# Another order of the row maxima, casts and projections in the first attention of a two-layer AdaLN kernel

## The chip, the cores and the metric

The kernel runs on one core of one Trainium2 chip, in one launch. The metric is the device time of the launch in microseconds. TensorE is called PE here, VectorE DVE or VectorE, ScalarE ACT, GpSimd POOL, and SyncE (which issues the DMAs) SP.

## The reference, cut to what matters

Two layers, each with an attention and a feed-forward block, each block modulated by a shift, a scale and a gate from a conditioning vector. Batch 4, 1024 tokens, width 128. The change lies in the attention of the first layer, which is causal and has 16 heads of 64:

```python
qkv = jnp.einsum('bse,ehd->bshd', x, w_qkv)
q, k, v = jnp.split(qkv, 3, axis=-1)
logits = jnp.einsum('bqhd,bkhd->bhqk', q, k) / jnp.sqrt(64)
logits = jnp.where(tril_mask, logits, neg)
probs = jax.nn.softmax(logits, axis=-1)
out = jnp.einsum('bhqk,bkhd->bqhd', probs, v)
return jnp.einsum('bshd,hde->bse', out, w_out)
```

The feed-forward of the first layer routes the top eighth of the tokens through a small attention and an MLP. The second layer is a full attention over the 1024 tokens with 16 heads of 8, and a top-2 mixture of 8 experts.

## The kernel before

All engines run lists written out by hand, ordered among themselves by semaphores. The first attention takes two heads at a time: 8 pairs for each of 4 batch elements, numbered n = 0 to 31. The maximum of each row of logits is found first, from bf16 copies of queries and keys, and then the logits are computed once more in fp32 with keys on the partitions, with the negated row maximum added by a matmul, so that the exponential can be taken straight out of PSUM.

PSUM is used as four pairs of banks (`banks[0]` to `banks[3]`); a pair holds a 128 x 512 tile for each of the two heads. Bank 4 gathers the product with the values, bank 5 serves the side steps, banks 6 and 7 (pair 3) serve the projections, the values, the rows of maxima and also the tiles of maxima.

For each pair of heads n:

- `project(n, 0)` and `project(n, 1)`: queries and keys, by PE into banks 6 and 7. ScalarE copies the queries out (`queries`), VectorE the keys (`keys`). `project_v`: the values, copied out by ScalarE (`values`). POOL casts queries and keys to bf16 (`cast_queries`, `cast_keys`); both have to be there before a maximum of that pair.
- Twelve maxima, `max_item(n, m)` on PE and `row_max(n, m)` on VectorE. `MAX_TILES` gives tile of queries and half of keys, and `max_pair` the PSUM pair. After the maxima of a half, VectorE's `final_max` makes `max_cols`, PE's `max_to_row` turns it into a row in bank 6 or 7, and ScalarE copies that to `m_row`.
- Twelve score tiles, `st_item(n, m)`, in PSUM pair 1 (m even) or 0 (m odd), an exponential of each on ScalarE (`exp_item`) into one of four ring slots or `p_sum`, a product with the values (`pv_item`) and, on POOL, `add_up`, which adds the tile to `p_sum`. A ring slot is free again when both have read it. Item 4 starts the second half of the queries, and the adds that follow it wait for product 4.
- `contexts` (VectorE copies the products out), `sums` (the denominators, by PE), `invert`, `normalise` (POOL).

The work is software pipelined over pairs. `double(n, i, steps)`, i = 0 to 5, issues on PE some maxima (of pair n for i = 0, otherwise of pair n + 1), scores 2i + 2 and 2i + 3, and products 2i and 2i + 1. In i = 0 it also issues `max_to_row(n, 1)` and `project(n + 1, 0)`, in i = 1 `project(n + 1, 1)` and `project_v(n + 1)`, in i = 4 `max_to_row(n + 1, 0)`. Each double holds two slots for side steps (`SLOT_STEPS`): the feed-forward of the element before, layer norms and the like, which run from PE to VectorE or ScalarE and back. Batch element 0 has few of them, the others about one a slot. The last pair of elements 1 to 3 (`LEAD_PAIRS`) is issued by `lead_pair`, together with the start of the second attention; the first pair of elements 0, 2 and 3 (`FIRST_PAIRS`) has its maxima ahead, by `first_pair`.

The order of maxima and scores within a double is `ORDER_IN`. A maximum in pair 3 waits until the one before it in that pair is reduced. Maxima 2, 5 and 8 (`LOW_PAIR`) go to pair 0, behind the exponential that last read it, and scores 9, 11 and 1 (`BEHIND_MAX`), which use pair 0 next, wait for their reduction.

Of the kernel before, what the change touches and what calls it, by code (L numbers as in the profile page):

```python
# [41 lines left out]
MAX_TILES = [(0, 0), (1, 0), (4, 1), (3, 0), (2, 0), (5, 1), (4, 0), (6, 1), (5, 0), (6, 0), (7, 0), (7, 1)]  # L42
# [7 lines left out]
SUMS_AT = 1  # L50
ROWS0_IN = 4
ORDER_IN = {0: ("max 10", "first", "second", "max 11"), 1: ("first", "second"), 2: ("first", "max 0", "second", "max 1"),
            3: ("max 2", "max 3", "first", "second", "max 4"), 4: ("max 5", "max 6", "first", "second", "max 7"), 5: ("max 8", "first", "max 9", "second")}
MAX_IN = {i: [int(what[4:]) for what in order if what[:3] == "max"] for i, order in ORDER_IN.items()}
LEAD_MAX_AT = {0: 10, 1: 11}
LEAD_ROWS1_AT = 2
FIRST_MAX = 10
ROW_BANK = (6, 7)
LOW_PAIR = {2: 8, 5: 10, 8: NI}
BEHIND_MAX = {1: 9, 9: 3, 11: 6}  # L60
# [4 lines left out]
def max_pair(n, m):  # L65

    if n in FIRST_PAIRS and m < FIRST_MAX:
        return 0 if m % 2 == 0 else 3
    return 0 if m in LOW_PAIR else 3

# [248 lines left out]
def adaln_kernel(nc, i, out):  # L319
# [5 lines left out]
    with ExitStack() as ctx:  # L325
# [480 lines left out]
        def _(pool):  # L806
# [55 lines left out]
            def first_attention(a):  # L862
                for p in range(NP):
                    n = NP * a + p
                    nxt = n + 1 < PAIRS and (p + 1 < NP or a == 0)
                    for m in range(NI):
                        if nxt and m == 2:
                            cast_queries(n + 1)
                        if nxt and m == 4:
                            cast_keys(n + 1)  # L870
                        add_up(n, m)
# [39 lines left out]
        def _(pe):  # L911
# [42 lines left out]
            def max_item(n, m):  # L954
# [11 lines left out]
                elif m in LOW_PAIR:  # L966
                    pe.wait_ge(sem("expd"), NI * (n - 1) + LOW_PAIR[m])
                elif m == 0:
                    pe.wait_ge(sem("v_evac"), 2 * n + 2)
                elif m == 9:  # L970
                    pe.wait_ge(sem("mrow_evac"), 2 * n + 1)
                else:
                    pe.wait_ge(sem("row_max"), NI * n + (m - 1 if m - 1 in LOW_PAIR else m))
# [10 lines left out]
            def max_to_row(n, c):  # L984

                pe.wait_ge(sem("neg_max"), 2 * n + c + 1)
                pe.wait_ge(sem("row_max"), NI * n + (NI if c else 6 if n in FIRST_PAIRS else 8))
# [4 lines left out]
            def st_item(n, m):  # L992
# [5 lines left out]
                if n in FIRST_PAIRS and m == 0:  # L998
                    if n:
# [3 lines left out]
                elif m in BEHIND_MAX:  # L1003
                    pe.wait_ge(sem("row_max"), NI * (n if m == 1 else n + 1) + BEHIND_MAX[m])
# [462 lines left out]
            def double(n, i, steps):  # L1467
                a, p = divmod(n, NP)
                for what in ORDER_IN[i]:
                    if what[:3] == "max":  # L1470
                        max_item(n if i == 0 else n + 1, int(what[4:]))
                    elif i + 1 < DOUBLES:
# [1144 lines left out]
```

## Time and profile before

| | |
|---|---|
| median of 3 runs | 2650.28 us (2643.85 to 2653.33) |
| the profiled execution | 2653.33 us, span 2651.5 us |
| mean granted clock of PE | 0.933 |
| busy: PE, VectorE, ScalarE, POOL | 2118.6, 1587.0, 1267.8, 877.6 us |

The span is from the first to the last instruction of the profiled execution. A busy share is an average over stages; first attentions lie at about 50 to 400, 400 to 700, 950 to 1300 and 1590 to 1950 us.

### The profile page before, as it was taken

The page shows a single profiled execution, that of the slowest core. Times are in us where ns is not written, and L with a number is a line of the kernel's source. Part 1 is how long each engine was busy: PE and PEld are TensorE (multiplying, and loading weights), DVE is VectorE, ACT ScalarE, POOL GpSimd, SP SyncE. Part 2 cuts the span into 40 slices and gives each one's busy share as a digit, 9 for nine tenths or more (in the row PEclk, how much of TensorE's full clock was granted, in tenths as well). Part 3 has the DMA queues.
Part 4 walks back from the last instruction along what each step waited for, and adds up shares of the span by engine and source line. Part 5 has one row for each costly group of instructions (what it writes and reads, how often), then busy time and mean ns, then how long its engine had stood idle before and what let it go on. Part 6 is the DMA issues. An engine that isn't in the chain of part 4 may idle for free.

```text
span 2651.5 us, 39915 instructions
## 1 busy us (share of the span) xinstructions
PE 2118.6 (80%) x14789; PEld 897.2 (34%) x14789; DVE 1587.0 (60%) x2754; ACT 1267.8 (48%) x2281; POOL 877.6 (33%) x938
## 2 busy tenths in 40 slices
PE   3989998888677788997868778899777687767776
PEld 2434454444221143444312124444431233122122
DVE  3544446555768556555676746654576777687732
ACT  1334333343258743342347774344326465657873
POOL 0656664553500034453511103554352100001203
PEclk9999999999999898989979999999988898899998
DMA  3000010000110010010210000000021100200000
GB/s 81 15 23 15 21 47 12 23 28 28 44 41 17 1 31 12 18 31 15 68 41 21 13 4 28 21 15 28 12 65 41 49 1 17 75 22 3 5 3 8
DMA packets 81199, 69.14 MB, mean 26 GB/s; under 512 B 46672, under 2 KB 62800, under 8 KB 80496
## 3 DMA queue, kind: packets, MB, share of 16 engines
q1 hardware_dynamic: 81008, 66.60, 9.0%
q8 instruction: 119, 1.95, 0.3%
q14 instruction: 72, 0.59, 0.1%
HBM read 57.58 MB, written 8.98 MB: 25 GB/s over the span
## 4 chain that ended last, share of the span: by engine, by line
PE 55%; DVE 24%; ACT 8%; issue 6%; POOL 4%; SPq 2%; DMA 0%; ACTq 0%; POOLq 0%; DVEq 0%
PE banks L913 52%; DVE pmax L2448 5%; DVE part_max L2046 4%; ACT ring L1837 3%; POOL p_sum L852 2%; POOL p_sum L854 2%; ACT room L1644 2%; ACT p_sum L1837 1%; DVE tmp L1940 1%; PE banks L1065 1%; SPq L702 1%; DVE room L1940 1%; DVE room L2198 1%; DVE x_b L1940 1%; DVE stats L2004 1%
## 5 line engine op out<-in xcount | busy, mean ns | idle before, releaser
L2448 DVE TENSOR_REDUCE pmax<-banks 128x2 f32<-128x1024 f32 x512 | 609.5, 1222 | 198.0 <-PE banks L913 195.0
L913 PE MATMUL banks<-qT,kT 64*128 64x512 f32 (+4 forms) x2048 | 449.8, 503 | 142.2 <-DVE part_max L2046 52.4
L913 PE MATMUL banks<-ring,v 128*9 128x512 f32 (+4 forms) x2816 | 543.4, 581 | 0.0
L2046 DVE TENSOR_REDUCE part_max<-banks 128x2 f32<-128x1024 f32 (+3 forms) x384 | 361.2, 956 | 290.3 <-PE banks L913 289.2
L852 POOL TENSOR_TENSOR p_sum<-p_sum,ring 128x512 f32<-128x512 f32 (+3 forms) x320 | 310.4, 970 | 606.2 <-PE banks L913 511.1
L1837 ACT ACTIVATE ring<-banks 128x512 f32<-128x512 f32 x768 | 416.4, 596 | 126.7 <-PE banks L913 123.8
L1603 ACT ACTIVATE ring<-banks 128x1024 f32<-128x1024 f32 (+3 forms) x320 | 239.5, 767 | 452.0 <-PE banks L913 406.3
L854 POOL TENSOR_TENSOR p_sum<-p_sum,ring 128x512 f32<-128x512 f32 (+3 forms) x320 | 310.9, 971 | 25.1
L885 POOL TENSOR_TENSOR room<-room 128x512 f32<-128x512 f32 x32 | 40.6, 1270 | 667.7 <-ACT room L1644 667.7
L913 PE MATMUL banks<-oT 64*128 64x512 bf16 x1024 | 187.7, 402 | 92.0 <-ACT ring L1837 39.3
L913 PEld LDWEIGHTS banks<-qT,kT 64*128 64x128 f32 (+1 forms) x2048 | 156.2, 171 | 292.0 <-DVE pmax L2448 80.8
L913 PE MATMUL banks<-p_sum,v 128*9 128x512 f32 (+1 forms) x768 | 217.5, 637 | 3.4 <-DVE oT L2067 3.2
L913 PEld LDWEIGHTS banks<-ring,v 128*9 128x9 f32 (+1 forms) x2816 | 112.7, 114 | 225.9 <-issue 145.6
L1837 ACT ACTIVATE p_sum<-banks 128x512 f32<-128x512 f32 x256 | 139.1, 596 | 96.1 <-PE banks L913 96.0
L913 PE MATMUL banks<-k_bf,q_bf 64*128 64x512 bf16 (+3 forms) x768 | 130.7, 343 | 28.6 <-DVE part_max L2046 26.9
L913 PEld LDWEIGHTS banks<-oT 64*128 64x128 bf16 x1024 | 42.8, 95 | 304.0 <-ACT ring L1837 157.8
L830 POOL CAST q_bf<-qT 128x512 bf16<-128x512 f32 x64 | 39.4, 616 | 318.8 <-ACT qT L1561 318.8
L913 PE MATMUL banks<-kT,qT 64*128 64x512 bf16 x512 | 103.0, 399 | 40.9 <-ACT ring L1837 26.1
L913 PE MATMUL banks<-hT,w_qk 128*128 128x512 f32 x256 | 129.3, 627 | 2.4 <-issue 0.9
L913 PE MATMUL banks<-m_row,ones_bf 64*128 64x512 bf16 (+3 forms) x768 | 130.2, 334 | 0.0
L2041 DVE COPY kT<-banks 128x512 f32<-128x512 f32 x64 | 43.8, 691 | 116.7 <-PE banks L913 112.1
L860 POOL TENSOR_TENSOR oT<-oT,inv_bc 128x1024 f32<-128x1024 f32 x32 | 75.4, 2356 | 88.5 <-DMA inv_bc<-softmax_inverses 88.5
(277 smaller groups left out, 2613.5 us busy)
## 6 DMA issues: line engine op xcount, KB each, us to landing
inv_bc<-softmax_inverses SPq DMA_DIRECT2D x64, 256.0 KB, 3.9
w_qk<-in_L_attn_w_qkv SPq DMA_DIRECT2D x64, 64.0 KB, 2.1
low<-in_L_ffn_attention_mask SPq DMA_DIRECT2D x4, 1024.0 KB, 5.9
stage<-rope_constants SPq DMA_DIRECT2D x4, 1024.0 KB, 4.8
x_b<-in_L_attn_x SPq DMA_DIRECT2D x4, 512.0 KB, 4.5
w_v<-in_L_attn_w_qkv SPq DMA_DIRECT2D x32, 64.0 KB, 2.1
stage<-in_L_ffn_w SPq DMA_DIRECT2D x8, 256.0 KB, 6.2
out<-x_b SPq DMA_DIRECT2D x16, 128.0 KB, 1.8
```

The lines of the kernel that those rows point to most:

```text
L852: pool.tensor_tensor(sv[:, 0, :], sv[:, 0, :], ring0[SLOT[m]][:, 0, 0:HALF - lo], ALU.add).then_inc(sem("added0"), 1)
L854: pool.tensor_tensor(sv[:, 1, :], sv[:, 1, :], ring0[SLOT[m]][:, 1, 0:HALF - lo], ALU.add).then_inc(sem("added"), 1)
L860: pool.tensor_tensor(ov, ov, inv_bc[:, :], ALU.mult).then_inc(sem("o_norm"), 1)
L885: pool.tensor_tensor(pv[:, 0:4, :], pv[:, 0:4, :], pv[:, 4:8, :], ALU.add).then_inc(sem("halved"), 1)
L913: return pe.matmul(dst, lhsT, rhs, start=start, stop=stop)
L1603: act.activation(dst, banks[st_pair(n, m)][:, :, lo:HALF], ACT.Exp, scale=SCALE0).then_inc(sem("expd"), 1)
L1644: ins = act.activation(prod[:, t % 4, e, :], side[:, (e % 4) * D:(e % 4 + 1) * D], ACT.Identity, bias=bias, scale=coef[:, t, e:e + 1])
L1837: act.activation(ring1[n % 8], bank[ST1_BANK[n % 3]][:, :], ACT.Exp, scale=SCALE).then_inc(sem("expd1"), 1)
L1940: return dve.tensor_tensor(dst, a, b_, op)
L2041: dve.tensor_copy(kT[n % 2][:, c * HALF:(c + 1) * HALF], bank[6 + c][:, :]).then_inc(sem("k_evac"), 1)
L2046: dve.reduce_max(part_max[:, :, t, c], banks[max_pair(n, m)][:, :, 0:w], AX).then_inc(sem("row_max"), 1)
L2448: dve.reduce_max(pmax1[:, :, g, t, c], banks[(0, 3)[USE1["max", m, b] % 2]][:, :, :], AX).then_inc(sem("row_max1"), 1)
```

## The change

It replaces the order of maxima, scores and projections in the doubles of the first attention. All maxima of a plain pair go to PSUM pair 3, three in each of doubles 3, 4, 5 (pair n + 1) and 0 (pair n), each followed by a score where there is one; none in double 2. Maxima 9 to 11 are now those of the pair's own double 0. `MAX_TILES` is in another order. `project(n + 1, 1)` is issued behind the products of double 1, `project_v` behind those of double 2. POOL casts the queries ahead of item 4 and the keys behind the add of item 5. In a lead pair maximum 10 alone goes to pair 0. The waits follow.

```diff
@@ -39,7 +39,7 @@
 RSQRT_MAGIC = float(0x5F3759DF)
 
 
-MAX_TILES = [(0, 0), (1, 0), (4, 1), (3, 0), (2, 0), (5, 1), (4, 0), (6, 1), (5, 0), (6, 0), (7, 0), (7, 1)]
+MAX_TILES = [(1, 0), (0, 0), (3, 0), (2, 0), (4, 1), (4, 0), (6, 1), (5, 1), (5, 0), (6, 0), (7, 0), (7, 1)]
 MAX_ITEMS = [(t, c, min(HALF, (t + 1) * P - c * HALF)) for t, c in MAX_TILES]
 EXP_ITEMS = [(c, j, max(0, j * P - c * HALF)) for c, order in enumerate([(0, 3, 1, 2), (0, 1, 2, 3, 4, 7, 5, 6)]) for j in order]
 NI = len(EXP_ITEMS)
@@ -48,16 +48,16 @@
 
 DOUBLES = NI // 2
 SUMS_AT = 1
+PROJECT_IN = {0: 0, 1: 1}
+VALUES_IN = 2
 ROWS0_IN = 4
-ORDER_IN = {0: ("max 10", "first", "second", "max 11"), 1: ("first", "second"), 2: ("first", "max 0", "second", "max 1"),
-            3: ("max 2", "max 3", "first", "second", "max 4"), 4: ("max 5", "max 6", "first", "second", "max 7"), 5: ("max 8", "first", "max 9", "second")}
-MAX_IN = {i: [int(what[4:]) for what in order if what[:3] == "max"] for i, order in ORDER_IN.items()}
-LEAD_MAX_AT = {0: 10, 1: 11}
+NEXT_MAX_IN = {3: (0, 1, 2), 4: (3, 4, 5), 5: (6, 7, 8)}
+OWN_MAX = (9, 10, 11)
+LEAD_MAX_AT = {0: (9, 10), 1: (11,)}
 LEAD_ROWS1_AT = 2
-FIRST_MAX = 10
+FIRST_MAX = 9
 ROW_BANK = (6, 7)
-LOW_PAIR = {2: 8, 5: 10, 8: NI}
-BEHIND_MAX = {1: 9, 9: 3, 11: 6}
+ROW_BEHIND = (5, 11)
 FIRST_PAIRS = [0] + [NP * a for a in range(2, B)]
 LEAD_PAIRS = [NP * (a + 1) - 1 for a in range(1, B)]
 
@@ -66,7 +66,7 @@
 
     if n in FIRST_PAIRS and m < FIRST_MAX:
         return 0 if m % 2 == 0 else 3
-    return 0 if m in LOW_PAIR else 3
+    return 0 if n in LEAD_PAIRS and m == 10 else 3
 
 
 def st_pair(n, m):
@@ -864,11 +864,11 @@
                     n = NP * a + p
                     nxt = n + 1 < PAIRS and (p + 1 < NP or a == 0)
                     for m in range(NI):
-                        if nxt and m == 2:
+                        if nxt and m == 4:
                             cast_queries(n + 1)
-                        if nxt and m == 4:
+                        add_up(n, m)
+                        if nxt and m == 5:
                             cast_keys(n + 1)
-                        add_up(n, m)
                         if m == 9 and (p or a == 1):
                             normalise(n - 1)
 
@@ -963,14 +963,14 @@
                         pe.wait_ge(sem("mrow_evac"), 2 * n + 1)
                     elif m:
                         pe.wait_ge(sem("row_max"), NI * n + m - 1)
-                elif m in LOW_PAIR:
-                    pe.wait_ge(sem("expd"), NI * (n - 1) + LOW_PAIR[m])
                 elif m == 0:
                     pe.wait_ge(sem("v_evac"), 2 * n + 2)
-                elif m == 9:
+                elif m == 6:
                     pe.wait_ge(sem("mrow_evac"), 2 * n + 1)
+                elif max_pair(n, m) == 0:
+                    pe.wait_ge(sem("expd"), NI * n)
                 else:
-                    pe.wait_ge(sem("row_max"), NI * n + (m - 1 if m - 1 in LOW_PAIR else m))
+                    pe.wait_ge(sem("row_max"), NI * n + m)
                 diag = c == t // 4
                 dst = banks[max_pair(n, m)]
                 for s in range(2):
@@ -984,7 +984,7 @@
             def max_to_row(n, c):
 
                 pe.wait_ge(sem("neg_max"), 2 * n + c + 1)
-                pe.wait_ge(sem("row_max"), NI * n + (NI if c else 6 if n in FIRST_PAIRS else 8))
+                pe.wait_ge(sem("row_max"), NI * n + ROW_BEHIND[c] + 1)
                 for t in range(4):
                     last = mm(bank[ROW_BANK[c]][:, t * P:(t + 1) * P], max_cols[:, 4 * c + t, :], eye_bf[:, :])
                 last.then_inc(sem("mrow_mm"), 1)
@@ -995,13 +995,13 @@
                 c, j, lo = EXP_ITEMS[m]
                 if j == 0:
                     pe.wait_ge(sem("mrow_evac"), 2 * n + c + 1)
-                if n in FIRST_PAIRS and m == 0:
-                    if n:
+                if n in FIRST_PAIRS and m < 2:
+                    if m == 1:
+                        pe.wait_ge(sem("row_max"), NI * n + FIRST_MAX)
+                    elif n:
                         pe.wait_ge(sem("expd1"), NI1 * (n // NP - 1))
                 elif n in LEAD_PAIRS and m:
                     pe.wait_ge(sem("expd"), NI * n + m)
-                elif m in BEHIND_MAX:
-                    pe.wait_ge(sem("row_max"), NI * (n if m == 1 else n + 1) + BEHIND_MAX[m])
                 else:
                     pe.wait_ge(sem("expd"), NI * n + m - 1)
                 diag = j * P >= c * HALF
@@ -1466,27 +1466,27 @@
 
             def double(n, i, steps):
                 a, p = divmod(n, NP)
-                for what in ORDER_IN[i]:
-                    if what[:3] == "max":
-                        max_item(n if i == 0 else n + 1, int(what[4:]))
-                    elif i + 1 < DOUBLES:
-                        st_item(n, 2 * i + (2 if what == "first" else 3))
-                    elif what == "first":
-                        st_item(n + 1, 0)
-                    elif n + 1 not in LEAD_PAIRS:
-                        st_item(n + 1, 1)
+                maxima = [(n, k) for k in OWN_MAX] if i == 0 else [(n + 1, k) for k in NEXT_MAX_IN.get(i, ())]
+                if i + 1 < DOUBLES:
+                    scores = [(n, 2 * i + 2), (n, 2 * i + 3)]
+                else:
+                    scores = [(n + 1, 0), (n + 1, 1)][:1 if n + 1 in LEAD_PAIRS else 2]
+                for r in range(3):
+                    if r < len(maxima):
+                        max_item(*maxima[r])
+                    if r < len(scores):
+                        st_item(*scores[r])
                 for step in SLOT_STEPS[a][p * NI + 2 * i]:
                     side_step(steps, step)
-                if i == 1:
-                    project(n + 1, 1)
                 pv_item(n, 2 * i)
                 pv_item(n, 2 * i + 1)
                 if i == 0:
                     max_to_row(n, 1)
-                    if p == NP - 1:
+                if i in PROJECT_IN:
+                    if p == NP - 1 and PROJECT_IN[i] == 0:
                         read_out(pe, ("lna1", a + 1))
-                    project(n + 1, 0)
-                if i == 1:
+                    project(n + 1, PROJECT_IN[i])
+                if i == VALUES_IN:
                     project_v(n + 1)
                 if i == ROWS0_IN:
                     max_to_row(n + 1, 0)
@@ -1498,8 +1498,8 @@
                 for m in range(NI):
                     if m + 1 < NI:
                         st_item(n, m + 1)
-                    if m in LEAD_MAX_AT:
-                        max_item(n, LEAD_MAX_AT[m])
+                    for k in LEAD_MAX_AT.get(m, ()):
+                        max_item(n, k)
                     if m == LEAD_ROWS1_AT:
                         max_to_row(n, 1)
                     pv_item(n, m)
@@ -1864,8 +1864,9 @@
                     side_step(steps, step)
                 if i == 0:
                     max_rows(n, 1)
+                if PROJECT_IN.get(i) == 0:
                     queries(n + 1)
-                if i == 1:
+                if i == VALUES_IN:
                     values(n + 1)
                 if i == ROWS0_IN:
                     max_rows(n + 1, 0)
@@ -2047,7 +2048,7 @@
 
             def final_max(n, c):
 
-                dve.wait_ge(sem("row_max"), NI * n + (5 if c == 0 else NI))
+                dve.wait_ge(sem("row_max"), NI * n + (4 if c == 0 else NI))
                 if n:
                     dve.wait_ge(sem("mrow_mm"), 2 * n - 1 + c)
                 tiles = slice(4 * c, 4 * c + 4)
@@ -2502,7 +2503,7 @@
                     keys(n)
                 elif k >= 3:
                     row_max(n, k - 3)
-                    if k == 7:
+                    if k == 6:
                         final_max(n, 0)
 
             def side_step(steps, step):
@@ -2518,18 +2519,20 @@
 
             def double(n, i, steps):
                 a, p = divmod(n, NP)
-                of = n if i == 0 else n + 1
-                for k in MAX_IN[i]:
-                    row_max(of, k)
-                    if k == 4:
-                        final_max(of, 0)
-                    if k == NI - 1:
-                        final_max(of, 1)
+                if i == 0:
+                    for k in OWN_MAX:
+                        row_max(n, k)
+                    final_max(n, 1)
+                for k in NEXT_MAX_IN.get(i, ()):
+                    row_max(n + 1, k)
+                    if k == 3:
+                        final_max(n + 1, 0)
                 for step in SLOT_STEPS[a][p * NI + 2 * i]:
                     side_step(steps, step)
                 if i == 1:
+                    contexts(n, 0)
+                if PROJECT_IN.get(i) == 1:
                     keys(n + 1)
-                    contexts(n, 0)
                 if i == 2 and (p or a == 1):
                     invert(n - 1)
                 if i == DOUBLES - 1:
@@ -2540,9 +2543,9 @@
             def lead_pair(n, steps):
                 a, p = divmod(n, NP)
                 for m in range(NI):
-                    if m in LEAD_MAX_AT:
-                        row_max(n, LEAD_MAX_AT[m])
-                        if m == 1:
+                    for k in LEAD_MAX_AT.get(m, ()):
+                        row_max(n, k)
+                        if k == NI - 1:
                             final_max(n, 1)
                     if m == 4:
                         contexts(n, 0)
```

## Rows read from the trace of the kernel before

**Rows 1.** The page: busy time of each engine (part 1), chain that ended last (part 4).
```profile
PE 2118.6 (80%) x14789; PEld 897.2 (34%) x14789; DVE 1587.0 (60%) x2754; ACT 1267.8 (48%) x2281; POOL 877.6 (33%) x938
...
PE 55%; DVE 24%; ACT 8%; issue 6%; POOL 4%; SPq 2%; DMA 0%; ACTq 0%; POOLq 0%; DVEq 0%
```

**Rows 2.** Stretches: a plain pair of element 0, and pairs of element 1.
```profile
core 0: us, PE busy (x) PEld busy (x) DVE busy (x) ACT busy (x) POOL busy (x), PEclk, DMA share, GB/s
...
99.90:134.23 34.33, 31.51 (x248) 14.91 (x249) 16.68 (x35) 13.68 (x19) 23.54 (x26) 1.00 0.09 23
...
410.00:660.00 250.00, 218.98 (x1610) 116.00 (x1609) 149.30 (x293) 94.45 (x163) 123.80 (x129) 0.97 0.09 24
```

**Rows 3.** The page, part 5 (two groups); waits of PE from 67.8 to 402.8 us.
```profile
L913 PE MATMUL banks<-qT,kT 64*128 64x512 f32 (+4 forms) x2048 | 449.8, 503 | 142.2 <-DVE part_max L2046 52.4
...
L913 PE MATMUL banks<-k_bf,q_bf 64*128 64x512 bf16 (+3 forms) x768 | 130.7, 343 | 28.6 <-DVE part_max L2046 26.9
...
PE banks L913 <- ACT ring L1603: 10.3, 5, 2.2
```

**Rows 4.** VectorE's groups by shape: the reductions into `part_max`.
```profile
L2046 DVE TENSOR_REDUCE part_max<-banks 128x2 f32<-128x1024 f32 x192 | 233.7, 1221 | 95.1 <-PE banks L913 94.2
...
L2046 DVE TENSOR_REDUCE part_max<-banks 128x2 f32<-128x768 f32 x64 | 61.4, 959 | 44.4 <-PE banks L913 44.4
...
L2046 DVE TENSOR_REDUCE part_max<-banks 128x2 f32<-128x512 f32 x64 | 44.2, 691 | 58.3 <-PE banks L913 58.2
...
L2046 DVE TENSOR_REDUCE part_max<-banks 128x2 f32<-128x256 f32 x64 | 27.0, 422 | 92.5 <-PE banks L913 92.3
```

**Rows 5.** Timeline, 118 to 136 us, three engines: start, busy us, what.
```profile
120.84 1.82 DVE L2046 TENSOR_REDUCE part_max<-banks 128x2 f32<-128x512 f32 x2 [1.02 <-PE banks L913]
...
122.81 0.34 PE L913 MATMUL banks<-k_bf,q_bf 64*128 64x384 bf16 x2 [0.17 <-DVE part_max L2046]
...
124.75 0.39 PE L913 MATMUL banks<-k_bf,q_bf 64*128 64x512 bf16 x2
...
124.85 0.60 ACT L1561 ACTIVATE m_row<-banks 128x512 bf16<-128x512 f32 x1 [1.49 <-PE banks L913]
...
125.18 1.23 DVE L2046 TENSOR_REDUCE part_max<-banks 128x2 f32<-128x1024 f32 x1 [0.93 <-PE banks L913]
...
125.50 1.13 PE L913 MATMUL banks<-qT,kT 64*128 64x512 f32 x4 [0.36 <-ACT m_row L1561]
```

**Rows 6.** Timeline of PE, 494 to 497 us: max 10, scores 2 and 3, max 11.
```profile
494.34 0.39 PE L913 MATMUL banks<-k_bf,q_bf 64*128 64x512 bf16 x2
...
494.57 0.81 PE L913 MATMUL banks<-qT,kT 64*128 64x384 f32 x4
...
495.49 0.65 PE L913 MATMUL banks<-qT,kT 64*128 64x256 f32 x4
...
496.19 0.38 PE L913 MATMUL banks<-k_bf,q_bf 64*128 64x512 bf16 x2
```

**Rows 7.** Timeline, 107 to 115 us, three engines: key cast, values, product 4, add.
```profile
107.35 0.61 POOL L840 CAST k_bf<-kT 128x512 bf16<-128x512 f32 x1 [0.15 <-DVE kT L2041]
...
108.50 2.05 PE L913 MATMUL banks<-w_v,hT 128*128 128x128 f32 x16
...
110.59 0.60 ACT L1561 ACTIVATE v<-banks 128x512 f32<-128x512 f32 x1 [0.30 <-PE banks L913]
...
113.27 1.08 PE L913 MATMUL banks<-p_sum,v 128*64 128x512 f32 x4
...
114.51 1.27 POOL L852 TENSOR_TENSOR p_sum<-p_sum,ring 128x512 f32<-128x512 f32 x1 [5.69 <-PE banks L913]
```

**Rows 8.** Timeline of PE, 478.88 us: score 11 of a pair with side steps.
```profile
478.88 1.23 PE L913 MATMUL banks<-qT,kT 64*128 64x256 f32 x4 [4.90 <-DVE part_max L2046]
```

**Rows 9.** A stretch of the second attention, columns as in rows 2.
```profile
792.00:858.00 66.00, 52.17 (x414) 14.16 (x413) 54.46 (x63) 50.89 (x92) 0.00 (x0) 1.00 0.06 17
```

## The prediction

> **What bounds the kernel now.** I read the page first: TensorE (PE) is busy for 80% of the span and carries most of the chain that ended last; VectorE (DVE) is the second link, and GpSimd (POOL) a small one [rows 1]. Then I cut the span into stretches. The change touches only the first attention of each batch element, 32 head pairs, of which 29 run in "doubles" and three in `lead_pair`. In one plain pair of batch element 0, 34.33 us from one `max_to_row` to the next, PE is busy for 31.51 us, VectorE for 16.68 and POOL for 23.54 [rows 2]. In batch elements 1 to 3 side steps are mixed in; the stretch from 410 us on has a little over five pairs in 250 us, PE 219 of it busy [rows 2]. So PE sets the pace of a pair, and what a new order is worth is what it adds to or takes from PE's idle time; its work does not change.
>
> Next the costliest groups with the idle time ahead of them: the scores (group qT, kT, which also holds matmuls of the second attention) waited 52.4 us for the reductions into `part_max`, the maxima (k_bf, q_bf) 26.9 us [rows 3]. Both waits exist because a PSUM pair is handed back only when VectorE has read it. In the plain pairs of element 0 there is one more wait, for an exponential that itself waits for a ring slot that POOL frees: 10.3 us in five waits [rows 3].
>
> **The change part by part.** Instructions on every engine are the same in number and size; only their order, the PSUM pair of maxima 2, 5 and 8, and the waits change.
>
> *One pair instead of two for the maxima.* Before, maxima 2, 5, 8 go to pair 0, so a matmul can fill one pair while VectorE reads the other. After, all twelve go through pair 3 (but for number 10 of the three lead pairs), so each one must wait for the reduction of the last. One trip is: PE start to reduction start 0.43 us (124.75 to 125.18), the reduction, and 0.15 us back to PE (122.66, the end of the two reductions from 120.84, to 122.81) [rows 5]. Reductions take 1.22, 0.96, 0.69 and 0.42 us for widths of 512, 384, 256 and 128 [rows 4]. So a trip is 1.81, 1.55, 1.27 and 1.0 us. Its cover is what PE issues between two maxima: the maximum itself (0.23 us, 494.34 to 494.57) and a score tile. Score 2 takes 0.92 us (494.57 to 495.49), score 3 0.70 us [rows 6]; other scores I scale from these: 1.3 for a full tile with mask, 0.5 for 128 columns.
>
> Double 0 now holds maxima 9, 10, 11, all 512 wide. From 9 to 10: 1.81 - 0.23 - 0.92 = 0.66 us of idle PE. From 10 to 11: 1.81 - 0.23 - 0.70 = 0.88. Before there were two maxima here with both scores between them, whose 1.85 us covered the trip. 1.54 us in 29 pairs is 44.7 us, the largest term.
>
> Double 5: max 6 waits until `m_row` is evacuated, as score 0 did. Before, max 8 filled 0.22 us of that wait (PE from 124.75, score 0 from 125.50 [rows 5]); now nothing does. From 7 to 8: 1.27 - 0.31 - 0.48 = 0.48. In element 0, where no side step lies between, 8 to 9 adds 1.81 - 0.23 - 1.23 = 0.35. Together 0.70 x 29 + 0.35 x 8 = 23 us.
>
> Double 4: 3 to 4 gives 1.55 - 0.30 - 0.92 = 0.33, 4 to 5 gives 0.07; the 0.17 us ahead of old max 7 [rows 5] goes; in element 0 `max_to_row` waits 0.36 for max 5. About 10 us.
>
> Double 3: 1 to 2 gives 1.0 - 0.62 = 0.35 us. Against it goes a wait ahead of old max 4, which I put at 0.3 us as the mean over its pairs. The two cancel but for 1 us.
>
> *Values later.* `project_v` moves from behind the value products of double 1 to behind those of double 2, straight ahead of max 0, which needs bank 7 back. PE is through with it at about 110.5, ScalarE's copy runs from 110.59 to 111.19 [rows 7], and PE follows such a copy 0.05 us later (125.45 to 125.50 [rows 5]): 0.76 us idle with nothing else to issue. A PE side step of slot 5 would hide it; element 0 has almost none, the others in about half their pairs: 18 x 0.76 = 14 us. The key cast is late by the same amount, not more: POOL's first add starts 1.24 us after product 4 starts (113.27 to 114.51), two halves take 2.7 and the cast 0.6, against 1.9 of products and 2.0 of `project_v` on PE [rows 7]. If POOL were late there, max 0 and all behind it on PE would wait.
>
> *Keys and casts.* `project(n + 1, 1)` behind products 2 and 3 costs nothing; PE keeps its work. `contexts` ahead of `keys` on VectorE is right, since the products now come first. `project_v` no longer stands behind VectorE's key copy; I give 1 us for that.
>
> *Gains.* Product 4 comes about 2.5 us earlier (`project_v` and two maxima no longer ahead of it), so POOL's train of adds starts earlier, by more than the 1.3 us that the key casts inside it cost. With PE itself slower the exponential 1 is no longer late: the 10.3 us of [rows 3] go. Scores 9, 11 and 1 no longer wait for reductions. But VectorE's lateness stays: at 478.88 PE stood 4.90 us because reduction 5 was queued behind a long side step [rows 8]; in the new order PE stands at max 4 behind reduction 3, in the same queue, for the same time. Where PE waits for VectorE anyway, the trips just ahead of it are free, and the reductions of max 0 and 1 no longer sit between VectorE and its side step. I count some 22 such places (52.4 us of waits at a mean of 2.4) and credit 1.6 us each, 35 us: 1.1 for the two reductions, 0.5 for trips.
>
> *Lead and first pairs:* one maximum moves into double 0 or step 0; under 2 us together, left at nothing with 0 to 3 as its bounds.
>
> The sum: 44.7 + 23 + 10 + 1 + 14 = 93 us; minus 10 for POOL, 1 for the keys, 35 where VectorE is late: +47, so I take +46. The profiled execution took 2653.33 us with a span of 2651.5 and is the slowest of three with a median of 2650.28. 2653.3 + 46 = 2699.
>
> The Trainium skill's page "Perfetto Trace Analysis", section Matmuls, says independent matmul groups should rotate through PSUM banks so that the evacuation of one overlaps the next one's matmuls. It speaks against this change, and the trip of 1.81 us in [rows 4, 5] is what it would price; by it alone, with no credit, the sum is the 93 us above.
>
> **Bounds.** Nothing in the trace shows the new order. Upper: no credit for lateness, +81, 2734. Lower: only double 0's trips in the plain half of the pairs count and the rest hides, about +15, 2668.
>
> **The rivals.**
>
> *Absorbed.* Pairs of elements 1 to 3 are held by the chain of side steps from PE to VectorE and back. If each PE delay there only shortens a wait behind VectorE, 21 of 29 pairs lose next to nothing: 8 pairs x 2.2 us = 18, less half, time 2662. For it: 52.4 us of waits that are not trips [rows 3]. Against: the trips of double 0 come after VectorE has caught up.
>
> *Faster.* The scores are freed from the reductions. If PE can issue scores, products and side work while VectorE is late, and VectorE catches up before the next maximum, the 52.4 us go, the 10.3 go, and of the 93 us of trips a third stays: 31 - 63 = -32, time 2621. It decides from the point where the maximum that takes the place of the freed score is itself not in the queue behind the side step. Against it: VectorE runs in order, and in each of doubles 3 to 5 the second maximum needs a reduction behind the same step.
>
> *The clock falls.* The granted clock was 0.97 from 410 us on [rows 2]. If more short waits took it to 0.93, another 8% of the time would run at 1.2 GHz and lose half its work: 0.04 x 36 x 29 = 42 us more, 2741. Against it: a stretch with PE busy for only 52.17 of 66 us, full of short waits, had clock 1.00 [rows 9]; the new waits are under 1 us each.
>
> The Trainium skill's "TensorE: Matmul & The Clock Gate", section on psum-queue depth-cycling, names this: micro-idles between groups that cycle through PSUM make the clock oscillate. By it the clock rival holds; [rows 9] do not bear it out.
>
> *Nothing changes* is not open: the order differs in every pair.
>
> **How the numbers follow.** My forecast 0.60 (2675 to 2725), absorbed 0.15 (2655 to 2672), the clock 0.10, faster 0.12, within 0.3% (8 us, about what this measurement can tell) for other reasons 0.03. From 2657 to 2738 lies all of the first, two thirds of the second and half of the third, with margins 0.77; I take 2655 to 2740. Slower by over 0.3%: 0.60 + 0.10 + 0.10 of the absorbed case = 0.80; same 0.08; faster 0.12.
>
> **What would show it.** In the profile after: a plain pair of element 0 at about 36.5 us; waits of PE for `part_max` ahead of k_bf, q_bf matmuls up from 26.9 to 80 or more and those ahead of qT, kT scores near nothing; the ring wait of 2.2 us gone; in each double 0 two waits of 0.7 and 0.9 us; before max 0 a wait of 0.8 for the value copy; VectorE's and POOL's busy time unchanged. I am wrong if the waits ahead of maxima stay under 50 us, or if waits behind VectorE's side steps shrink by more than 35.

## The result and the profile after

The changed kernel takes 2691.45 us (median of 4 runs, 2690.79 to 2692.15), the kernel before 2648.76 us (median of 4 runs); the ratio is 1.0162, 95% interval 1.0142 to 1.0181. That is 42.7 us slower, where +46 was forecast. (The forecast of 2699 us added the 46 to 2653.3 us, the slowest execution of the kernel before.) The profiled execution of the changed kernel has a span of 2693.9 us, 42.4 more than before; it took 2695.66 us, 4.2 above the median, so stretches read from its trace are good to a few microseconds only.

The page after, part 1 (busy time), part 4 (chain) and the two groups of part 5 that answer to [rows 1] and [rows 3]:

```profile
PE 2123.6 (79%) x14785; PEld 901.8 (33%) x14789; DVE 1580.4 (59%) x2754; ACT 1270.2 (47%) x2281; POOL 869.4 (32%) x938
...
PE 58%; DVE 24%; ACT 9%; issue 6%; SPq 1%; POOL 1%; DMA 0%; ACTq 0%; POOLq 0%; DVEq 0%
...
L913 PE MATMUL banks<-qT,kT 64*128 64x512 f32 (+4 forms) x2048 | 449.9, 501 | 69.1 <-DVE pmax L2449 40.9
...
L913 PE MATMUL banks<-k_bf,q_bf 64*128 64x512 bf16 (+3 forms) x768 | 136.6, 346 | 154.5 <-DVE part_max L2047 118.3
```

Busy times are those of before within 10 us on every engine. The idle time has moved and grown: ahead of the maxima (k_bf, q_bf) PE waited 118.3 us for `part_max` in place of 26.9; ahead of the scores (qT, kT) that wait is no longer the largest, and what is left, 40.9 us for `pmax`, belongs to the second attention. VectorE's reductions of `part_max` carry 7% of the chain.

A plain pair of element 0 now takes 36.24 us (from `max_to_row` at 104.33 to the next at 140.57) in place of 34.33. The timeline after, some of its rows from 117 to 139 us on three engines (start, busy us, what, idle before and its releaser):

```profile
117.15 2.05 PE L913 MATMUL banks<-w_v,hT 128*128 128x128 f32 x16
...
119.24 0.60 ACT L1561 ACTIVATE v<-banks 128x512 f32<-128x512 f32 x1 [0.30 <-PE banks L913]
...
119.98 0.28 PE L913 MATMUL banks<-k_bf,q_bf 64*128 64x256 bf16 x2 [0.78 <-ACT v L1561]
...
129.47 0.60 ACT L1561 ACTIVATE m_row<-banks 128x512 bf16<-128x512 f32 x1 [1.49 <-PE banks L913]
...
130.22 0.34 PE L913 MATMUL banks<-k_bf,q_bf 64*128 64x384 bf16 x2 [0.78 <-ACT m_row L1561]
...
133.08 0.39 PE L913 MATMUL banks<-k_bf,q_bf 64*128 64x512 bf16 x2 [0.43 <-DVE part_max L2047]
...
134.75 0.69 DVE L2068 COPY oT<-banks 128x512 f32<-128x512 f32 x1
...
134.89 0.39 PE L913 MATMUL banks<-k_bf,q_bf 64*128 64x512 bf16 x2 [0.18 <-DVE part_max L2047]
...
136.72 0.39 PE L913 MATMUL banks<-k_bf,q_bf 64*128 64x512 bf16 x2 [0.52 <-DVE part_max L2047]
...
138.53 0.39 PE L913 MATMUL banks<-k_bf,q_bf 64*128 64x512 bf16 x2 [0.76 <-DVE part_max L2047]
```

Max 0 (119.98) stands 0.78 us for the copy of the values, max 6 (130.22) 0.78 us for `m_row`, max 8 (133.08) 0.43, and the three maxima of double 0 (134.89, 136.72, 138.53) 0.18, 0.52 and 0.76 us, each for the reduction of the one before. From start to start the three lie 1.83 and 1.81 us apart: that is the trip of 1.81 us of the prediction. The context copy (134.75) shares VectorE with them. The wait of 1.40 to 2.2 us for an exponential ahead of score 3 is gone.

By batch element, from the first row of maxima to the last (busy time of each engine, then the granted clock), before:

```profile
core 0: us, PE busy (x) PEld busy (x) DVE busy (x) ACT busy (x) POOL busy (x), PEclk, DMA share, GB/s
...
55.83:402.63 346.80, 313.24 (x2430) 157.33 (x2432) 159.32 (x227) 128.71 (x178) 209.77 (x224) 0.97 0.09 23
...
402.63:696.18 293.55, 251.94 (x1848) 130.38 (x1844) 183.50 (x374) 108.44 (x181) 146.99 (x153) 0.95 0.10 28
...
944.90:1300.82 355.92, 309.25 (x2206) 156.92 (x2206) 208.47 (x376) 129.54 (x213) 170.92 (x177) 0.93 0.10 28
...
1591.65:1945.66 354.01, 307.77 (x2206) 155.88 (x2206) 208.19 (x376) 129.53 (x213) 171.32 (x177) 0.93 0.09 27
```

and after:

```profile
54.73:420.05 365.32, 316.53 (x2434) 158.87 (x2434) 159.75 (x228) 129.56 (x178) 207.93 (x224) 0.98 0.09 22
...
420.05:728.93 308.88, 259.46 (x1849) 134.05 (x1848) 181.35 (x375) 109.30 (x181) 145.82 (x153) 0.94 0.10 27
...
976.97:1341.56 364.59, 308.94 (x2222) 157.48 (x2218) 206.36 (x376) 131.39 (x215) 169.50 (x177) 0.95 0.10 28
...
1627.31:1990.46 363.15, 308.47 (x2222) 157.55 (x2218) 206.08 (x376) 131.40 (x215) 168.71 (x177) 0.95 0.09 27
```

The four stretches grow by 18.5, 15.3, 8.7 and 9.1 us, 51.7 in all; the stages between and behind them, whose code is nearly the same, give 9.3 back (the rest of the span, 1301.2 us before and 1292.0 after). Elements 2 and 3 lose half of what element 0 does. In them PE's granted clock is 0.95 in place of 0.93. In element 1 it is 0.94 in place of 0.95, and half of what that element loses is no idle time: PE is busy 7.5 us longer with as many matmuls.

### The profile page after: what moved, and what is told of

It is laid out like the page before. It is cut to its first block, busy times and chain, and to the rows that moved or that the text cites. A ratio compares the mean times of both kernels' runs of the same rounds, so it can differ in the third digit from the quotient of the medians.

```text
span 2693.9 us, 39899 instructions
## 1 busy us (share of the span) xinstructions
PE 2123.6 (79%) x14785; PEld 901.8 (33%) x14789; DVE 1580.4 (59%) x2754; ACT 1270.2 (47%) x2281; POOL 869.4 (32%) x938
## 4 chain that ended last, share of the span: by engine, by line
PE 58%; DVE 24%; ACT 9%; issue 6%; SPq 1%; POOL 1%; DMA 0%; ACTq 0%; POOLq 0%; DVEq 0%
PE banks L913 56%; DVE part_max L2047 7%; DVE pmax L2449 5%; ACT ring L1837 3%; ACT room L1644 1%; ACT p_sum L1837 1%; PE banks L1065 1%; DVE h L2017 1%; DVE tmp L1941 1%; DVE room L1941 1%; DVE stats L2005 1%; PE banks L1415 1%; DVE room L2199 1%; DVE pick L2204 1%; DVE x_b L1941 1%
## 5 line engine op out<-in xcount | busy, mean ns | idle before, releaser
L2047 DVE TENSOR_REDUCE part_max<-banks 128x2 f32<-128x1024 f32 (+3 forms) x384 | 367.4, 958 | 333.1 <-PE banks L913 332.0
L913 PE MATMUL banks<-ring,v 128*9 128x512 f32 (+4 forms) x2816 | 537.4, 575 | 0.0
L913 PE MATMUL banks<-qT,kT 64*128 64x512 f32 (+4 forms) x2048 | 449.9, 501 | 69.1 <-DVE pmax L2449 40.9
L913 PE MATMUL banks<-k_bf,q_bf 64*128 64x512 bf16 (+3 forms) x768 | 136.6, 346 | 154.5 <-DVE part_max L2047 118.3
L913 PEld LDWEIGHTS banks<-k_bf,q_bf 64*128 64x128 bf16 x768 | 45.9, 94 | 221.4 <-issue 216.7
L2068 DVE COPY oT<-banks 128x512 f32<-128x512 f32 x64 | 44.1, 690 | 114.2 <-PE banks L913 110.5
```

What stands on the lines that cost most here:

```text
L913: return pe.matmul(dst, lhsT, rhs, start=start, stop=stop)
L2047: dve.reduce_max(part_max[:, :, t, c], banks[max_pair(n, m)][:, :, 0:w], AX).then_inc(sem("row_max"), 1)
L2068: dve.tensor_copy(oT[n % OSLOTS][:, c * HALF:(c + 1) * HALF], bank[4][:, :]).then_inc(sem("o_out"), 1)
```

## The experiments

**e1: take away the trips of double 0 alone.** In the changed kernel:

```diff
-                        row_max(n, k)
+                        row_max(n, k, short=k < 11)     # reads [:, :, 0:P]
                     final_max(n, 1)
+                    for r in range(2):
+                        dve.reduce_max(fill_out[:, r, :], ones[:, :].unsqueeze(1).to_broadcast([P, 5, P]), AX)
...
```

> The changed kernel, but in each double 0 the reductions of maxima 9 and 10 read 128 of their 512 columns (so those row maxima leave out three quarters of the columns), and two reductions of a constant tile of about the same length in sum stand behind the last one, so that VectorE's work per pair stays. Theory (a single PSUM pair costs the trip to VectorE and back): the two waits of the trace after, 0.53 and 0.76 us in each of 29 pairs, 37 us in all, go, because a trip of 1.0 us is shorter than the score tile between the maxima; less what was hidden behind VectorE in elements 1 to 3: 2691.5 - 30 = 2661, at least 2654. Rival (absorbed; the pairs of elements 1 to 3 are held by the side steps): only element 0's eight pairs gain, 10 us, 2681. If double 0 has nothing to do with the loss: 2691.

Measured: 2656.6 us, ratio to before 1.0039 (1.0026 to 1.0052): 35 us gone. The two reductions put in take 0.81 us each, what the two shortened ones lost. Timeline of PE, the same three maxima:

```profile
98.52 0.39 PE L914 MATMUL banks<-k_bf,q_bf 64*128 64x512 bf16 x2 [0.18 <-DVE part_max L2048]
...
99.65 0.40 PE L914 MATMUL banks<-k_bf,q_bf 64*128 64x512 bf16 x2
...
100.66 0.39 PE L914 MATMUL banks<-k_bf,q_bf 64*128 64x512 bf16 x2
```

Max 10 (99.65) and max 11 (100.66) follow without a wait, 1.13 and 1.01 us after the one before, and a plain pair falls from 36.2 to 34.7 us, by the 1.5 that was worked out. Eight plain pairs at that price are 12 us of the 35; the other 23 come from the 21 pairs of elements 1 to 3, 1.1 a pair (an estimate from the medians). The stretches of the two profiled executions give 10.3, 13.2, 9.8 and 6.9 us for the four elements, 40.2 in all, but they are of one execution each. So about a quarter of these trips was hidden in elements 1 to 3; the rival that the side steps hold nearly all of them is out.

**e2: the second PSUM pair alone.** In the kernel before:

```diff
-LOW_PAIR = {2: 8, 5: 10, 8: NI}
-BEHIND_MAX = {1: 9, 9: 3, 11: 6}
+LOW_PAIR = {}
+BEHIND_MAX = {}
...
-                elif m == 9:
+                elif m == 8:
                     pe.wait_ge(sem("mrow_evac"), 2 * n + 1)
+                    pe.wait_ge(sem("row_max"), NI * n + m)
...
```

> The kernel before with one thing changed: maxima 2, 5 and 8 go to pair 3 like the others (order, projections and casts as before). Theory (it is the second PSUM pair that was worth the time): in this order 2 and 3, and 5 and 6, stand next to each other, so the trips cost 0.8, 0.95 and 0.3 us in a pair, 2.05 x 29 = 59 us, less the waits of scores 9, 11 and 1 for reductions and what is hidden where VectorE is late: 2650 + 35 = 2685, between 2670 and 2700. Rival (the loss of the changed kernel is from where the maxima, projections and casts stand, and the second pair is worth little): 2650 to 2657.

Measured: 2706.3 us, ratio 1.0225 (1.0211 to 1.0238): 58 us slower than before, more than the whole change and above my range of 2670 to 2700. Timeline of PE, the waits ahead of maxima in one pair of element 0, and the first of them in the next pair (154.82):

```profile
120.46 0.39 PE L913 MATMUL banks<-k_bf,q_bf 64*128 64x512 bf16 x2 [1.53 <-DVE part_max L2049]
...
126.00 0.39 PE L913 MATMUL banks<-k_bf,q_bf 64*128 64x512 bf16 x2 [0.88 <-DVE part_max L2049]
...
130.74 0.39 PE L913 MATMUL banks<-k_bf,q_bf 64*128 64x512 bf16 x2 [0.89 <-ACT m_row L1564]
...
132.54 0.39 PE L913 MATMUL banks<-k_bf,q_bf 64*128 64x512 bf16 x2 [0.22 <-DVE part_max L2049]
...
154.82 0.39 PE L913 MATMUL banks<-k_bf,q_bf 64*128 64x512 bf16 x2 [0.61 <-DVE part_max L2049]
```

The waits are near the prices per pair (0.61, 0.88 and 0.22 us ahead of maxima 3, 6 and 9, expected 0.8, 0.95 and 0.3; the 1.53 at 120.46 has a layer norm's statistics on VectorE ahead of the reduction). But they do not fall where I put them. A plain pair takes 34.36 us (295.49 to 329.85), as long as before: there the trips stand in place of the ring wait of [rows 3]. The loss is in elements 1 to 3: from the first row of maxima of an element to its last, as above but from `max_to_row` on PE, elements 2 and 3 take 16.2 and 20.0 us more, over 2 us a pair. I had credited a good part of it as hidden there. Why it is more than the price is not shown. Against the same single pair in the old order, the rest of the change (distribution, projections and casts) is worth some 15 us.

**e3 and e4: the projections and casts back.** e3 in the changed kernel, cut; e4 is its last hunk alone:

```diff
-VALUES_IN = 2
+VALUES_IN = 1
...
+                if i == 1:
+                    project(n + 1, 1)
                 pv_item(n, 2 * i)
                 pv_item(n, 2 * i + 1)
...
-                        if nxt and m == 4:
+                        if nxt and m == 2:
                             cast_queries(n + 1)
-                        add_up(n, m)
-                        if nxt and m == 5:
+                        if nxt and m == 4:
                             cast_keys(n + 1)
+                        add_up(n, m)
```

> The changed kernel with the projections and casts where they were: the key projection ahead of products 2 and 3, the values behind them in double 1, queries and keys cast ahead of items 2 and 4. Theory: the waits ahead of max 0 go (13 us for the value copy, 5 us for the key cast in the trace after); against that product 4 is 2 us later and the values wait a little for the key copy: 2691.5 - 14 = 2677. Rival (product 4 and with it POOL's adds come too late again, and the ring wait of 2.2 us returns in element 0): 2691.

> The changed kernel with only POOL's casts where they were (queries ahead of item 2, keys ahead of item 4). e3, which had the projections back as well, came out 5 us slower than the changed kernel and not 14 faster. Theory now (the late projections win more, by giving VectorE time, than the wait of 0.78 us for the values costs; the casts are worth little): 2691.5 - 3 = 2688, since in the trace after the key cast ended a wait of 2.4 us in each of elements 2 and 3. Rival (it was the casts that made e3 slow: early casts hold up POOL's adds): 2697.

Measured: e3 2696.7 us (ratio 1.0198, 1.0184 to 1.0213), e4 2689.1 us (1.0158, 1.0141 to 1.0175). The casts are worth nothing that the measurement can tell. With them equal (e3 against e4), the early projections cost 7.6 us; that is both projections together, keys and values. In element 0 they save what I had worked out (a plain pair 35.4 us for 36.2), so the loss is in elements 1 to 3. The wait for the values goes, and PE waits more for `part_max`: over the whole execution 144.1 us in 180 waits in e3, where e4 has 123.9 in 172 (one execution each, that of e3 its slowest). What fits is that the late `project_v` gives VectorE two more microseconds to be through with its side step before max 0 is asked for; no run has that apart.

**e5 and e9: the ring wait of before.** In the kernel before, e5 and (second line) e9:

```diff
-                        if m == 9 and (p or a == 1):
+                        if m == 11 and (p or a == 1):
+                        if m == (11 if p else 9) and (p or a == 1):
                             normalise(n - 1)
```

> The kernel before with normalise(n - 1) on POOL behind the last add of pair n in place of behind the one before the last but one. Theory (the 2.2 us in which PE stood in plain pairs of element 0 is POOL's train of adds, and the 2.36 us of the normalisation lie in it): the five waits of 10.3 us in all go: 2650 - 9 = 2641. Rival (another wait takes their place, such as the row maximum 11 behind its reduction): 2650.

> The kernel before with normalise(n - 1) behind the last add of pair n, but where it was in the first pair of an element. e5 did it everywhere: plain pairs fell from 34.3 to 32.2 us, but in the first pair of element 1 PE waited 6.1 us for POOL's oT in place of 2.2. Theory: the 4 us come back: 2642 - 4 = 2638. Rival (POOL's train is late there anyway): 2642.

Measured: e5 2642.2 us (0.9974, 0.9962 to 0.9986), e9 2636.9 us (0.9958, 0.9945 to 0.9971). A plain pair falls from 34.3 to 32.2 us in e5: the ring wait of [rows 3] was POOL's train of adds, and the normalisation of 2.36 us in it. In e9, which spares the first pair of each element, the later normalisation is worth about 10 us to the kernel before, as much as the prediction credited to the changed one.

**e7 and e8: POOL's adds against VectorE.** From pair 8 on, in both kernels, POOL adds 16 columns of each tile; the denominators leave out the rest:

```diff
+                    wide = HALF - lo if n < NP else 16
-                    pool.tensor_tensor(sv[:, 0, :], sv[:, 0, :], ring0[SLOT[m]][:, 0, 0:HALF - lo], ALU.add).then_inc(sem("added0"), 1)
+                    pool.tensor_tensor(sv[:, 0, 0:wide], sv[:, 0, 0:wide], ring0[SLOT[m]][:, 0, 0:wide], ALU.add).then_inc(sem("added0"), 1)
```

> The kernel before, but from pair 8 on POOL adds 16 columns of each tile in place of all (the denominators leave out the rest). In the trace before, small VectorE instructions of the layer norm's scales take 1.1 to 1.2 us in place of 0.17 while POOL's adds run, and PE waits 8.4 us for them in each of elements 2 and 3 (9.1 in element 1). Theory (VectorE's side steps are held up by POOL's adds): these waits shrink by 5 us each and others with them: 2648 - 20 = 2628. Rival (their lengths have nothing to do with POOL): 2645.

> The same cut of POOL's adds in the changed kernel. In the trace after, two of the three long layer norms run ahead of POOL's adds and take 0.17 us an instruction, so less is to be gained: theory, 2691.5 - 8 = 2683, and the distance between the two kernels grows from 43 to some 55 us, the part that the new order won back by moving VectorE's work away from POOL's. Rival (nothing was won back so): the distance stays 43.

Measured: e7 (before, cut) 2575.4 us, ratio 0.9732 (0.9715 to 0.9749); e8 (after, cut) 2644.7 us, ratio 0.9993 (0.9983 to 1.0003). The page's busy times of e7 and of e8:

```profile
PE 2087.9 (81%) x14789; PEld 882.5 (34%) x14789; DVE 1521.7 (59%) x2754; ACT 1266.8 (49%) x2281; POOL 521.5 (20%) x938
```

```profile
PE 2099.9 (79%) x14789; PEld 893.9 (34%) x14789; DVE 1525.8 (58%) x2754; ACT 1269.8 (48%) x2281; POOL 514.7 (19%) x938
```

VectorE has the same 2754 instructions and is busy 65 us less than before in e7, 55 us less than after in e8. The cut gives 73 us to the old order and 47 to the new one, far more than I expected of both, and the distance between the orders grows from 43 to 69 us. So the old order suffers 26 us more from the full adds than the new one does. Part of these gains is PE's own pace: with the same matmuls it is busy 31 us less in e7 (granted clock 0.949 for 0.933) and 24 us less in e8 (0.949 for 0.939), which leaves 42 and 23 us of idle time, 19 of the 26. Where PE waits for VectorE's layer norms (tile `h`) shows most of that. Waits of PE in the kernel before, then in the changed one (us in all, times, longest):

```profile
PE banks L1065 <- DVE h L2016: 82.4, 13, 9.1
```

```profile
PE banks L1065 <- DVE h L2017: 65.4, 13, 8.3
```

The change took 17 us off them, and the short adds bring both near 60 (63.9 in e7, 59.7 in e8), 18.5 us less in the old order and 5.7 in the new one. The cut takes POOL's own time away too, and no run has that apart; but the waits of PE for the ring in the kernel before lie in element 0 [rows 3], where nothing is cut.

**e6 and e10: late projections with two pairs, and the same with one.** e6 in the changed kernel, cut:

```diff
-NEXT_MAX_IN = {3: (0, 1, 2), 4: (3, 4, 5), 5: (6, 7, 8)}
-OWN_MAX = (9, 10, 11)
+NEXT_MAX_IN = {3: (0, 1, 2), 4: (4, 5, 6), 5: (7, 8, 9)}     # max 3 behind the products of double 3
+OWN_MAX = (10, 11)                                            # one ahead of scores 2 and 3, one behind
+LOW_PAIR = {0: 8, 4: 10, 7: NI}
+BEHIND_MAX = {9: 1, 11: 5}                                    # and score 1 behind max 7
...
-                        add_up(n, m)
-                        if nxt and m == 5:
+                        if nxt and m == 4:
                             cast_keys(n + 1)
-                        if m == 9 and (p or a == 1):
+                        add_up(n, m)
+                        if m == (11 if p else 9) and (p or a == 1):
```

In e10 `LOW_PAIR` and `BEHIND_MAX` are empty and all twelve maxima of a plain pair go to pair 3.

> The changed kernel's late projections with two PSUM pairs for the maxima again: in plain pairs maxima 0, 4 and 7, each first in its double, go to pair 0 and scores 9, 11 and 1 wait for their reductions; four maxima in double 3 (the last behind the products), three in 4 and 5, two in double 0; keys cast ahead of item 4; normalise behind the last add but in the first pair of an element. Waits left in a plain pair of element 0 by the trips: 0.35 + 0.2 + 0.35 + 0.55 + 0.48 + 0.36 + 0.4 = 2.7 us, so 34.0 us a pair against 34.3 before and 36.25 after the change. Theory (late projections are a gain in elements 1 to 3, one pair is the loss): 2640, from 2630 to 2650. Rival (the distribution gains nothing, and three maxima in double 5 cost what they did): 2655.

> e6 with one thing changed: maxima 0, 4 and 7 go to pair 3 like the others. Theory (the second PSUM pair is what the change lost, in any order): about 2.0 us more in each of 29 pairs (max 0 behind the value copy, maxima 3 and 4 next to each other at 1.25, 4 to 5 at 0.33, less the waits of scores), a quarter of it hidden: 2619 + 43 = 2662, from 2650 to 2675. Rival (in the order with late projections the second pair is worth little, and e6 owes its time to the distribution and the normalisation): 2625 to 2635.

Measured: e6 2618.95 us, ratio 0.9895 (0.9878 to 0.9912); e10 2653.0 us, ratio 1.0027 (1.0015 to 1.0038). e6 beats both kernels, by 1.1% and 2.7%. The second pair is worth 34 us in this order, 58 in the old one. Here element 0 shares in it: a plain pair takes 36.2 us in e10. Against e9, which has the same normalisation, the late projections, the casts and the new distribution win 18 us. The page of e6:

```profile
PE 2108.3 (81%) x14789; PEld 886.0 (34%) x14789; DVE 1576.7 (60%) x2754; ACT 1267.4 (48%) x2281; POOL 875.4 (33%) x938
...
L915 PE MATMUL banks<-qT,kT 64*128 64x512 f32 (+4 forms) x2048 | 447.6, 500 | 134.8 <-DVE part_max L2057 59.1
...
L915 PE MATMUL banks<-k_bf,q_bf 64*128 64x512 bf16 (+3 forms) x768 | 132.4, 340 | 31.2 <-DVE part_max L2057 29.8
```

A plain pair takes 34.0 us, as forecast; the time as a whole is 21 us below the 2640 that I expected, and that is in elements 1 to 3.

## Why the prediction was right, and where it was not

*The bound and the mechanism.* PE sets the pace, its work stays, and the loss is idle time ahead of maxima that must wait for the reduction of the one before. It stands in the trace after: 118.3 us for the forecast "80 or more", a plain pair of 36.24 us for "about 36.5", the ring wait gone. Against a plain pair without the ring wait (32.2 us in e5) that is 4.0 us more, and the terms of the prediction for a plain pair (double 0, doubles 5, 4 and 3, values later) add up to 1.54 + 1.05 + 0.59 + 0.05 + 0.76 = 4.0. e2 and e10 show that the second PSUM pair is worth 58 and 34 us.

*Double 0, 44.7 us.* The largest term, and e1 measures it at 35 us. Per plain pair it is 1.5 us, as worked out; some 10 us were hidden in elements 1 to 3. The sum had 0.5 us in 22 places, 11 us, in its credit for that.

*Doubles 5, 4 and 3.* Max 8's wait was put at 0.48 and is 0.43 us; that for `m_row` 0.78 against 0.75. These were not run apart; only the sum for a plain pair above bears them out.

*Values later, +14 us: this step failed.* The wait is there (0.78 us, forecast 0.76), but the step priced only the wait. e3 and e4 show that moving the projections is a gain of 7.6 us as a whole. The step left out what the same move does to the waits for `part_max` (144.1 us with the early projections, 123.9 with the late ones). The term is wrong by 22 us and in sign.

*VectorE late, -35 us: right in sign, too large, and its larger part on grounds that no run bears out.* The 11 us for hidden trips are in e1. The 24 us for two reductions less ahead of the side steps were not run apart. What the runs show is another gain from the new order: PE waits 17 us less for the layer norms, and e7 and e8 put what the new order spares against POOL's adds at up to 26 us. The step named neither POOL nor its contention. If the other terms stand as forecast and the projections at -7.6, the measured 42.7 us leave this credit some 17 us in place of 35 (an estimate). So values later came out some 22 us too high and this credit some 17 too large; the two errors went against each other, and that the total came within 3.3 us of +46 is in part luck.

*The rivals.* Absorbed: out by e1. Faster: the 52.4 us of waits of the scores went, as it said, and came back ahead of the maxima. The clock: over the whole span it went from 0.933 to 0.939, with 171 waits of PE for `part_max` in place of 81; only element 1 has a lower one (0.94 for 0.95, 7.5 us more of PE's busy time), and a fall of 0.04 over all pairs, which this rival needs, did not come. Micro-idles that make the clock oscillate, which the Trainium skill's page "TensorE: Matmul & The Clock Gate" describes in its section "A second HAM failure mode: psum-queue depth-cycling", are not borne out by these clocks. The rule of the Trainium skill's page "Perfetto Trace Analysis", section Matmuls, to rotate through PSUM banks, agrees with e2 and e10, at 58 and 34 us.

## What to carry to other kernels

Price a buffer that is taken away by the trip it leaves bare: start to start with the reader (here 0.43 + 1.22 + 0.15 us) less what the writer issues in between. When an item is moved, price both what it waits for in its new place and whom its own length covers there. And look at which instructions on other engines will run beside each other after the move: in e7, VectorE freed from POOL's full adds (and POOL from its own time) was worth 73 us, more than the whole change.

## What the runs showed that was not expected

VectorE's small instructions wait for POOL's adds. In the kernel before, timeline of VectorE (start, busy us), in the scales of a layer norm, in the stretch of element 2:

```profile
1212.00 1.20 DVE L1986 SCALAR_TENSOR_TENSOR ntmp<-nbits 128x8 f32<-128x8 f32 x1
...
1213.24 0.17 DVE L1940 TENSOR_TENSOR ntmp<-ntmp,nvar 128x8 f32<-128x8 f32 x1
...
1213.44 1.12 DVE L1988 SCALAR_TENSOR_TENSOR rstd<-ntmp,nbits 128x8 f32<-128x8 f32 x1
...
1214.59 0.17 DVE L1986 SCALAR_TENSOR_TENSOR ntmp<-rstd 128x8 f32<-128x8 f32 x1
...
1214.79 1.17 DVE L1940 TENSOR_TENSOR ntmp<-ntmp,nvar 128x8 f32<-128x8 f32 x1
```

and of POOL:

```profile
1211.92 1.26 POOL L852 TENSOR_TENSOR p_sum<-p_sum,ring 128x512 f32<-128x512 f32 x1 [5.69 <-PE banks L913]
...
1213.26 1.27 POOL L854 TENSOR_TENSOR p_sum<-p_sum,ring 128x512 f32<-128x512 f32 x1
...
1214.67 1.26 POOL L852 TENSOR_TENSOR p_sum<-p_sum,ring 128x512 f32<-128x512 f32 x1
```

Operations on 128 x 8 numbers take 1.12 to 1.20 us where one of POOL's adds runs, and end with it (1212.00 + 1.20 = 1213.20, POOL 1211.92 + 1.26 = 1213.18; 1213.44 + 1.12 = 1214.56, POOL 1214.53); the ones that start in the gap between two adds (1213.24, 1214.59) take 0.17. PE waits for the end of that side step:

```profile
1221.02 1.09 PE L1065 MATMUL banks<-consts,h 128*128 128x128 f32 x4 [8.41 <-DVE h L2016]
```

In the changed kernel the same chain starts in a stretch of 8.07 us in which POOL stands idle, ahead of its first add behind product 4 (1250.22). Timeline of VectorE, then of PE:

```profile
1247.96 0.17 DVE L1987 SCALAR_TENSOR_TENSOR ntmp<-nbits 128x8 f32<-128x8 f32 x1
...
1248.16 0.17 DVE L1941 TENSOR_TENSOR ntmp<-ntmp,nvar 128x8 f32<-128x8 f32 x1
...
1248.36 0.17 DVE L1989 SCALAR_TENSOR_TENSOR rstd<-ntmp,nbits 128x8 f32<-128x8 f32 x1
```

```profile
1253.08 0.63 PE L1065 MATMUL banks<-consts,h 128*128 128x128 f32 x4 [0.17 <-DVE h L2017]
```

A wait of 8.41 us has become 0.17, and the four matmuls behind it take 0.63 us in place of 1.09. The same happens in element 3 (8.41 to 0.18 us), while in element 1 a wait of 9.11 us stays at 8.34. The Trainium skill, page "SBUF — State Buffer", section "Who interferes with whom", says that a VectorE instruction with two inputs in SBUF contends with a GpSimd instruction that reads SBUF, and that the one issued first blocks the other. The rows above agree: operations with two SBUF inputs grow from 0.17 to between 1.12 and 1.20 us when an add of POOL was issued first, and those issued just ahead of an add do not.
